# A graph layer and an attention layer: h moved through DRAM to be transposed, and another setup

### What does this kernel compute?

```python
h = jnp.maximum(_layernorm(x, axis=-1), 0.0)
x = x + (adj @ (h @ W + b)) / adj.sum(-1)                      # layer 0
h = jnp.maximum(_layernorm(x, axis=-1), 0.0)
query, keyt, value = h @ Wq.T + bq, h @ Wk.T + bk, h @ Wv.T + bv
weight = adj * jnp.exp(query @ keyt.T)
x = x + (weight / weight.sum(-1)) @ value                       # layer 1
```

### What does the change do?

For batches 1 to 7, except the second half of batch 7, h is no longer transposed on TensorE. VectorE transposes each half batch in 32x32 blocks into `hb` (two instructions), SyncE sends `hb` to the DRAM tensor `ht_dram` with four transfers, and when these have landed fetches the whole transposed half batch, 512 KB, into the space of `h1` with one transfer. ScalarE and VectorE then form `ht_hi` and `ht_lo` from there instead of from PSUM. The places of h and v in the step table move: h from steps 8 (and 0) to 9 (and 1), the first v from (9, 3) to (10, 1). In the setup, the row sums of the first tile are taken on VectorE (`take_sums`) instead of through ScalarE and TensorE, the bias products ride on the weight products, and the splitting of the weights is spread over ScalarE and VectorE.

```diff
-SIDE = {(6, 1): ("y", 1, 0), (6, 3): ("y", 1, 1), (8, 1): ("h", 1, 0), (8, 3): ("h", 1, 1),
-        (9, 3): ("v", 1, 0), (10, 3): ("v", 1, 1), (11, 2): ("z", 1, 0), (12, 1): ("z", 1, 1),
+
+
+SIDE = {(6, 1): ("y", 1, 0), (6, 3): ("y", 1, 1), (9, 2): ("h", 1, 0), (9, 3): ("h", 1, 1),
+        (10, 1): ("v", 1, 0), (10, 3): ("v", 1, 1), (11, 2): ("z", 1, 0), (12, 1): ("z", 1, 1),
         (12, 3): ("v", 1, 2), (13, 2): ("v", 1, 3), (14, 1): ("y", 1, 2), (14, 3): ("y", 1, 3),
-        (0, 1): ("h", 0, 2), (0, 3): ("h", 0, 3), (1, 3): ("z", 0, 2), (2, 2): ("z", 0, 3),
-        (3, 1): ("v", 0, 4), (4, 1): ("v", 0, 5), (4, 3): ("v", 0, 6), (5, 2): ("v", 0, 7)}
-
-
-FIRST = {(0, 1): None, (0, 3): None, (1, 1): ("h", 0, 2), (1, 3): ("h", 0, 3), (2, 2): ("z", 0, 2),
-         (3, 1): ("z", 0, 3), (3, 3): ("v", 0, 4), (4, 1): None, (4, 2): ("v", 0, 5), (4, 3): None,
+        (1, 2): ("h", 0, 2), (1, 3): ("h", 0, 3), (2, 1): ("z", 0, 2), (2, 3): ("z", 0, 3),
...
+LAST = {(0, 1): ("h", 0, 2), (0, 3): ("h", 0, 3), (1, 2): None, (1, 3): None, (2, 3): None,
+        (3, 1): ("z", 0, 3), (3, 2): None, (3, 3): ("v", 0, 4)}
...
+        hb = sb("hb", [P, C // R, QT, R])
+        htf = h1.rearrange("p q c -> p (q c)").rearrange("p (k x) -> p k x", k=CH)
+        ht_dram = nc.dram_tensor("ht_dram", [C, Q], F32).ap()
...
+        def by_pe(a, c):
+            return a == 0 or a == B - 1 and c == 1
...
+        def moved(a, c):
+
+            return NC * (a - 1) + c
...
+        def by_tile(cols):
+            return cols.rearrange("p (k g r) -> p k g r", k=QT, g=G)
+
+        def by_group(cols):
+            return cols.rearrange("p (g k r) -> p k g r", g=G, k=QT)
...
+            def send_h(a, c):
+                sp.wait_ge(hb_ready, 2 * moved(a, c) + 2)
+                sp.wait_ge(htf_in, 16 * moved(a, c))
+                for g in range(G):
+                    sp.dma_start(ht_dram.rearrange("(e l) (g x) -> g l e x", l=R, g=G)[g],
+                                 hb[R * g:R * g + R].rearrange("l e k x -> l e (k x)")).then_inc(hb_out, 16)
+
+            def fetch_h(a, c):
+                sp.wait_ge(hb_out, LOAD * (moved(a, c) + 1))
+                if moved(a, c) > 0:
+                    sp.wait_ge(ht_lo_ready, nth(4, a, 2 * c - 1))
+                sp.dma_start(htf[:, :, :], ht_dram.rearrange("(k p) x -> p k x", p=P)).then_inc(htf_in, 16)
...
+                    a, c = (b, 1) if t == 0 else (b + 1, 0)
+                    moves = t in (0, 8) and a < B and not by_pe(a, c)
+                    if moves:
+                        send_h(a, c)
                     if t == 0 and b + 2 < B:
                         load_x(b + 2, 0)
+                    if moves:
+                        fetch_h(a, c)
...
-                    act.wait_ge(ht_done, nth(4, a, n - 1))
+                    act.wait_ge(ht_lo_ready, nth(4, a, n - 1))
...
-                if kind == "h":
-                    act.wait_ge(ht_done, nth(4, a, n))
+                if kind == "h" and by_pe(a, n // 2):
+                    act.wait_ge(ht_done, n + 1 if a == 0 else n + 3)
                     act.activation(ht_hi[:, n % 2, cols], bank, ACT.Copy).then_inc(ht_hi_ready, 1)
+                elif kind == "h":
+                    act.wait_ge(htf_in, 16 * (moved(a, n // 2) + 1))
+                    act.activation(by_tile(ht_hi[:, n % 2, cols]), by_group(htf[:, n % 2]),
+                                   ACT.Copy).then_inc(ht_hi_ready, 1)
...
+            def transpose_h(a, n):
+
+                k = slice(2 * (n % 2), 2 * (n % 2) + 2)
+                dve.wait_ge(h1_ready, nth(KT, a, 2 * n + 1))
+                dve.wait_ge(hb_out, LOAD * moved(a, n // 2))
+                dve.transpose(hb.rearrange("p e k x -> p k e x")[:, k],
+                              h1[:, k].rearrange("p k (e x) -> p k e x", x=R)).then_inc(hb_ready, 1)
...
+                elif kind == "h" and not by_pe(a, n // 2):
+                    dve.wait_ge(ht_hi_ready, nth(4, a, n))
+                    dve.tensor_tensor(by_tile(ht_lo[:, n % 2, cols]), by_group(htf[:, n % 2]),
+                                      by_tile(ht_hi[:, n % 2, cols]), ALU.subtract).then_inc(ht_lo_ready, 1)
...
+            def take_sums():
+
+                dve.wait_ge(sums_done, 1)
+                dve.tensor_tensor(pf[:, 0].rearrange("p (k m) -> p k m", k=QT),
+                                  bank_s[:, :].rearrange("p (k m) -> p k m", k=QT),
+                                  ident[:, None, :].to_broadcast([P, QT, P]), ALU.mult).then_inc(sums_read, 1)
+                dve.wait_ge(sums_read, 1)
+                link(dve.tensor_reduce(rsum[:, 0:QT], pf[:, 0].rearrange("p (k m) -> p k m", k=QT),
+                                       AXIS, ALU.add))
...
+                    if t in (0, 8):
+                        a, c = (b, 1) if t == 0 else (b + 1, 0)
+                        if a < B and not by_pe(a, c):
+                            transpose_h(a, 2 * c + 1)
...
+                    if t in (7, 15) and b + 1 < B and not by_pe(b + 1, t // KT):
+                        transpose_h(b + 1, 2 * (t // KT))
...
-                        pe.transpose(att[:, CH + k, P * o:P * o + P], wv_f[:, o, ch], ident[:, :])
-                    for o in range(CH):
-                        pe.matmul(att[:, CH + k, C:C + 1], wk_f[:, o, ch], bqk[:, 0, o:o + 1],
-                                  start=(o == 0), stop=(o == CH - 1))
...
+                        mm = pe.transpose(att[:, CH + k, P * o:P * o + P], wv_f[:, o, ch], ident[:, :])
...
-            def turn_sums():
-                pe.wait_ge(sums_ready, 1)
-                for k in range(QT):
-                    mm = pe.matmul(bank_t[:, k:k + 1], sums[0:1, P * k:P * k + P], ones[0:1, 0:1],
-                                   start=True, stop=True)
-                mm.then_inc(sums_turned, 1)
...
+                elif kind == "z" and n == 2 and not by_pe(a, 1):
+                    pe.wait_ge(x1_ready, nth(4, a, 3))
...
-                    pe.wait_ge(ht_lo_ready, nth(4, a, 1))
+                    pe.wait_ge(x1_ready, nth(4, a, 1))
...
-                elif kind == "h":
+                elif kind == "h" and by_pe(a, n // 2):
                     pe.wait_ge(h1_ready, nth(KT, a, QT * (n // 2) + QT - 1))
                     bank_free(*op)
                     for r in range(QT):
                         mm = pe.transpose(bank[:, P * r:P * r + P],
                                           h1[:, r, P * (n % 2):P * (n % 2) + P], ident[:, :])
                     mm.then_inc(ht_done, 1)
+                elif kind == "h":
+                    return
...
-            turn_sums()
```

More of the change, by code:

```diff
@@ L8 @@
 ACT = mybir.ActivationFunctionType
+AXIS = mybir.AxisListType.X
 P = 128
@@ L18 @@
 HALVES = 6
-SIDE = {(6, 1): ("y", 1, 0), (6, 3): ("y", 1, 1), (8, 1): ("h", 1, 0), (8, 3): ("h", 1, 1),
[1 row of a table removed]
+SIDE = {(6, 1): ("y", 1, 0), (6, 3): ("y", 1, 1), (9, 2): ("h", 1, 0), (9, 3): ("h", 1, 1),
[1 row of a table added]
         (12, 3): ("v", 1, 2), (13, 2): ("v", 1, 3), (14, 1): ("y", 1, 2), (14, 3): ("y", 1, 3),
[2 rows of a table removed]
-FIRST = {(0, 1): None, (0, 3): None, (1, 1): ("h", 0, 2), (1, 3): ("h", 0, 3), (2, 2): ("z", 0, 2),
-         (3, 1): ("z", 0, 3), (3, 3): ("v", 0, 4), (4, 1): None, (4, 2): ("v", 0, 5), (4, 3): None,
[2 rows of a table added]
+FIRST = {(1, 2): None, (1, 1): ("h", 0, 2), (1, 3): ("h", 0, 3), (2, 1): None, (2, 2): ("z", 0, 2),
+         (2, 3): None, (3, 1): ("z", 0, 3), (3, 2): None, (3, 3): ("v", 0, 4), (4, 1): None, (4, 2): ("v", 0, 5), (4, 3): None,
          (5, 1): ("v", 0, 6), (5, 2): None, (5, 3): ("v", 0, 7), (6, 1): None, (6, 2): ("y", 1, 0)}
-LAST = {(1, 3): None, (2, 1): ("z", 0, 2), (2, 2): None, (3, 1): ("z", 0, 3), (3, 3): ("v", 0, 4)}
+LAST = {(0, 1): ("h", 0, 2), (0, 3): ("h", 0, 3), (1, 2): None, (1, 3): None, (2, 3): None,
+        (3, 1): ("z", 0, 3), (3, 2): None, (3, 3): ("v", 0, 4)}
 SUMS = {1: [(1, 1)], 3: [(1, 2)], 4: [(1, 3)], 6: [(1, 4), (1, 5)], 8: [(1, 6)], 9: [(1, 7)], 14: [(2, 0)]}
@@ L123, in build @@
         ones_r = sb("ones_r", [P, P], F32R)
-        sums = sb("sums", [P, Q])
         mhalf = sb("mhalf", [P, QT])
@@ L135, in build @@
         bprod = sb("bprod", [P, CH])
+        bsum = sb("bsum", [P, 1])
         bz = sb("bz", [P, CH])
@@ L139, in build @@
         w_f = xs[:, 16:18, :]
-        wq_f = xs[:, 18:20, :]
+        wq_b = hb.rearrange("p e k x -> p (e k x)").rearrange("p (k x) -> p k x", k=CH)[:, :, 0:C + 1]
+        wq_f = wq_b[:, :, 0:C]
         wk_f = xs[:, 20:22, :]
@@ L169, in build @@
         sums_done = sem("sums_done")
-        sums_ready = sem("sums_ready")
-        sums_turned = sem("sums_turned")
+        sums_read = sem("sums_read")
         bprod_ready = sem("bprod_ready")
@@ L174, in build @@
         setup_dve = sem("setup_dve")
+        bq_placed = sem("bq_placed")
+        w_hi_ready = sem("w_hi_ready")
         w_ready = sem("w_ready")
+        products_hi = sem("products_hi")
```

(91 more changed lines are left out.)

### What did one profiled run look like?

How to read it: one execution, slowest core, us unless ns; L and a number is a source line. 1 busy time by engine, 2 the same in 40 slices (tenths; PEclk the granted TensorE clock), 3 DMA queues, 4 the chain that set the end, 5 groups by cost and what they waited for, 6 DMA issues and landing times.

```text
span 717.9 us, 12533 instructions
## 1 busy us (share of the span) xinstructions
PE 704.6 (98%) x4248; PEld 626.7 (87%) x4248; DVE 452.7 (63%) x1132; ACT 474.4 (66%) x862; POOL 461.1 (64%) x429
## 2 busy tenths in 40 slices
PE   5999999999999999999999999999999999999998
PEld 5887898989889898888988889898898989888897
DVE  6787566766766566675766756666566755735433
ACT  5577767677676667676676776767777576745443
POOL 5777768566765766667665766766667565653433
PEclk9899999999999999999999999999999999999999
DMA  9994654256551665434662455524645245200101
GB/s 205 263 250 106 146 147 126 52 132 177 136 129 31 148 147 147 118 78 116 153 183 61 118 126 145 143 59 118 173 136 138 53 99 138 72 18 1 29 11 50
DMA packets 99711, 83.93 MB, mean 117 GB/s; under 512 B 8768, under 2 KB 91968, under 8 KB 99648
## 3 DMA queue, kind: packets, MB, share of 16 engines
q1 hardware_dynamic: 98464, 82.35, 46.1%
q10 hardware_dynamic: 1184, 0.79, 0.4%
HBM read 74.71 MB, written 8.39 MB: 116 GB/s over the span
## 4 chain that ended last, share of the span: by engine, by line
PE 89%; DVE 1%; ACT 1%; issue 0%; POOL 0%; DVEq 0%
PE att L912 8%; PE att L910 8%; PE att L911 8%; PE agg L910 8%; PE agg L911 8%; PE agg L912 8%; PE bank_s L910 7%; PE bank_s L911 7%; PE bank_s L912 7%; PE bank_t L910 6%; PE bank_t L912 6%; PE bank_t L911 6%; PE bank_t L1098 2%; ACT h L531 0%; DVE xs L732 0%
## 5 line engine op out<-in xcount | busy, mean ns | idle before, releaser
L465 POOL TENSOR_TENSOR lo<-pf,hi 128x512 fp32r<-128x512 f32 x128 | 165.8, 1295 | 184.8 <-ACT hi L631 184.7
L396 POOL TENSOR_TENSOR lo<-a_t,hi 128x512 fp32r<-128x512 f32 x124 | 160.2, 1293 | 10.8 <-ACT hi L504 9.6
L886 DVE TENSOR_TENSOR pf<-bank_s,a_t 128x512 f32<-128x512 f32 x118 | 81.4, 690 | 104.6 <-ACT bank_s L618 104.0
L912 PE MATMUL att<-v_hi,lo 128*128 128x258 f32 x512 | 144.4, 282 | 0.0
L910 PE MATMUL att<-v_hi,hi 128*128 128x258 f32 x512 | 144.2, 282 | 0.0
L911 PE MATMUL att<-v_lo,hi 128*128 128x256 f32 x512 | 144.1, 281 | 0.0
L618 ACT ACTIVATE bank_s<-bank_s,gk 128x512 f32<-128x512 f32 x118 | 77.9, 660 | 87.8 <-PE bank_s L912 86.6
L631 ACT ACTIVATE hi<-pf 128x512 fp32r<-128x512 f32 x128 | 80.8, 631 | 65.2 <-DVE pf L886 61.5
L911 PEld LDWEIGHTS att<-v_lo,hi 128*128 128x128 f32 x512 | 96.5, 188 | 4.2
L910 PEld LDWEIGHTS att<-v_hi,hi 128*128 128x128 f32 x512 | 96.3, 188 | 4.3
L912 PEld LDWEIGHTS att<-v_hi,lo 128*128 128x128 f32 x512 | 96.7, 189 | 0.0
(11 more groups left out here) (180 smaller groups left out, 1466.9 us busy)
## 6 DMA issues: line engine op xcount, KB each, us to landing
rows<-in_adj_dram SPq DMA_DIRECT2D x124, 256.0 KB, 4.7
nat<-in_adj_dram SPq DMA_DIRECT2D x240, 128.0 KB, 2.7
xs<-in_x_dram SPq DMA_DIRECT2D x60, 128.0 KB, 4.2
out_dram<-xs SPq DMA_DIRECT2D x60, 128.0 KB, 2.3
rows<-in_adj_dram SPq DMA_DIRECT2D x6, 128.0 KB, 3.8
xs<-in_x_dram SPq DMA_DIRECT2D x4, 64.0 KB, 2.7
xs<-in_x_dram ACTq DMA_DIRECT2D x4, 64.0 KB, 3.2
rows<-in_adj_dram ACTq DMA_DIRECT2D x2, 128.0 KB, 3.8
```

Of the source, the lines that this page charges most:

```text
L396: pool.tensor_tensor(lo[:, adj_buf(n)], a_t[:, n % RING], hi[:, adj_buf(n)], ALU.subtract).then_inc(a_lo_ready, 1)
L465: pool.tensor_tensor(lo[:, w], pf[:, t % 2], hi[:, w], ALU.subtract).then_inc(p_lo_ready, 1)
L886: dve.tensor_tensor(pf[:, t % 2], score_bank(b, t), a_t[:, (TILES * b + t) % RING], ALU.mult).then_inc(p_ready, 1)
L912: return pe.matmul(dst, l_lo, r_hi, start=False, stop=stop)
```

### How fast was the old version?

| what | before |
|---|---|
| time, median of 3 runs | 720.15 us (719.95 to 721.51) |
| the profiled execution's own time | 719.66 us |
| its span | 717.9 us |
| TensorE busy | 704.6 us, 98% |
| VectorE busy | 452.7 us, 63% |
| ScalarE busy | 474.4 us, 66% |
| transposes of h on TensorE | 128 matmuls |
| bytes moved | 83.93 MB, 117 GB/s on average |

### Did it help?

The edit cost 10.6% of the run time.

| what | before | after |
|---|---|---|
| time, median of 6 runs | 719.66 us | 796.37 us (792.64 to 799.8) |
| ratio | | 1.106 (95% interval 1.1042 to 1.1077) |
| the profiled execution: time, span | 719.66, 717.9 us | 793.62, 791.8 us |
| TensorE busy | 704.6 us, 98% | 715.6 us, 90% |
| mean granted clock of TensorE | 0.994 | 0.963 |

A forecast was written before the change was run, and what follows sets the result against it. TensorE, busy 98% of the span, was taken to bound the kernel. 720.15 us, less 13.4 for transposes and setup, plus 44 for waits in 13 moved halves, gave 751 us, range 722 to 770; slower 0.80.

The forecast's parts named there:

- TensorE bounds the kernel, and 26 groups of transposes at 0.44 us are gained: TensorE, busy 98% of the span, loses 26 of 32 transpose groups at 0.44 us each: 11.4 us gained.
- The shorter setup gives 2 us: In the setup before the loop: 2 us more allowed as gain, beside the 11.4 us of the transposes.
- The chain from h to TensorE: From h to a moved half's first v or z: TensorE waits 2.5 to 4.5 us, about 3.4, 13 times, 44 us.
- The rows ahead of the send hold it up: In the queue: the megabyte of rows requested in step 7 occupies it until about 366.9; the 512 KB send follows, to 369.
- What makes TensorE wait is lost once, at its length: On TensorE in the loop: what makes it wait is lost; the waits were entered as 44 us.
- With short waits it would end at 707 us: Strongest opposite case: send overlaps rows, ScalarE and TensorE drift, waits under 1 us; with none about 707 us; faster 0.17.

### Why the prediction had the sign right and the size wrong

The forecast was 751 us (722 to 770), and 796.37 us were measured. The main cause of the slowdown is that TensorE now waits for h on its way through DRAM, in each of the 13 moved halves. It idles 57.3 us for the low part of h, and 22.8 us more are lost because the clock is halved after 12 of the 13 waits. With the same transfers and vector work, but the data used untransposed and without waiting for the trip, the kernel took 737.93 us, 58.4 us less: idle fell by 35.5 us, to 21.8 us, and the mean granted clock was 0.998. 35.5 us of idle and 22.8 us of clock make 58.3 us.

- **TensorE bounds the kernel, and 26 groups of transposes at 0.44 us are gained.** No run did this part alone. Taking 11.4 us for it, the account of the run that did not wait for the trip (17.6 us above the kernel before worked out, 17.8 us measured) and that of the changed kernel, below, close to within 2 us.
- **The shorter setup gives 2 us.** Too much: the first exponential of the loop starts at 61.17 instead of 62.11 us, 0.9 us sooner.
- **The chain from h to TensorE.** It was predicted in its parts. TensorE was to reach the first use 7.8 us after the block transposes were done, and reached it after 7.9 us in the first half that begins at 399.24 us. ScalarE and VectorE were to need 3 us after the fetch, and needed 2.9. The trip from the block transposes to the landed fetch was to take 7.4 to 9.4 us and took 10.8 us (8.0 to 11.0 us over the 13 halves): SyncE took 1.4 us until it requested the fourth send, the send landed 5.1 us later, and the fetch took 4.2 us. This term of the sum was undersized: 3.4 us of waiting for each half were forecast, 44 us in all, and 4.4 us were measured, 57.3 us in all. First halves waited 3.1 to 6.0 us, second ones 3.5 to 3.8 us.
- **The rows ahead of the send hold it up.** Right, but for a part only: with the rows requested behind the fetch, 43.4 of the 57.3 us of idle stayed, and the time was 777.78 us. In five of the six second halves the wait stayed at 3.5 us: there 512 KB of x still stood ahead of the fetch, and VectorE's first subtraction ended only 0.55 us after an instruction of GpSimd that it overlapped. No run separates these two.
- **What makes TensorE wait is lost once, at its length.** This is the step that failed: nothing in the sum stood for the clock. After 12 of the 13 waits the granted clock stood at 0.50 (1.2 GHz) for some microseconds of work. When the waits were filled with matmuls whose result is thrown away, the mean granted clock rose from 0.963 to 0.998 and the time fell by 22.8 us, to 773.55 us. That is still above 770 us, by the undersized wait of the chain and by some 7 us of edges and short waits that the sum had left out too. The Trainium skill ("TensorE: Matmul & The Clock Gate", section "HAM oscillation — how this bites in real kernels") tells of a kernel that waits for a DMA ahead of every tile of its work and starts each one at the lower clock; the trace agrees, with 12 of 13 waits.
- **With short waits it would end at 707 us.** Not with these places in the step table: without any wait for the trip it is 737.93 us, as ScalarE's order alone (rounding, row sum, rounding) still makes TensorE wait 1.6 us at the first halves and 1.09 and 0.66 us at the second ones.

The sum as measured: -11.4 (transposes) - 0.9 (setup) + 57.3 (idle) + 22.8 (clock) = 67.8 us. About 4 us are edges of 15 waits, 0.27 us each: what a wait cost beyond its listed idle in the kernel that did not wait for the trip. About 3 us are six waits of 0.22 us for `xs` with their edges. Together these are 75 of the 76.7 us. The rest was not traced further. It was not tried whether later places for h, z and v in the step table would hide the trip.

### What carries over to other kernels?

Work taken off the bounding engine is worth its time only if what replaces it is ready when that engine comes to its first use: count the distance from the last input to that use on both sides before moving work to another route, here 7.9 us of TensorE's work against 13.7 us of transfers, roundings and subtraction. When TensorE will wait, price the clock after the wait besides the wait. And take a round trip through memory by its parts: here the requests before the last send (1.4 us), its landing (5.1 us) and the fetch (4.2 us) stood one after the other.

### What did the runs show that had not been expected?

- Matmuls without use made a kernel faster: 198 of them in the waits, 45.5 us of work, took 796.37 down to 773.55 us, by keeping the clock.
- Of the changed kernel's 13 waits the one of 3.06 us left the clock at 1.00, and the twelve others, of 3.45 to 6.0 us, were followed by work at 0.50. The length alone does not decide it: with the rows requested behind the fetch, waits of 2.94, 3.02 and 3.05 us were followed by 0.50. With the waits filled by matmuls, so that at most 0.4 to 1.6 us of one was left at a stretch, the mean clock was 0.998.
- In second halves VectorE's first subtraction, 0.69 us long by itself, took up to 1.8 us where it overlapped with a GpSimd instruction, and ended some 0.55 us after it. While that held, TensorE waited 3.45 to 3.48 us, although the fetched data was there 0.8 to 2.0 us after TensorE had stopped.
- A wait on TensorE costs some 0.27 us beyond its listed idle even at full clock: in the kernel that did not wait for the trip, 1.78 us between the starts, less the ordinary distance, for 1.61 us listed, and about 0.1 us more in the next start.
- In the changed kernel SyncE started the fourth of the four requests of 128 KB 1.3 to 2.5 us after the first, mostly 1.4 us; a single request took up to 1.52 us.
